# A graph layer in one pass: half of the edge softmax moves ahead of the unit loop's end, half into the chunk loop, and ScalarE takes part of the last pass's sums of squares

## The chip, the cores and the metric

One NeuronCore of a Trainium2 chip runs the kernel. The metric is the device time of one execution in microseconds (us). Engines: TensorE (PE), VectorE (DVE), ScalarE (ACT), GpSimd (POOL) and SyncE (SP), which only issues DMAs here. The 16 DMA engines are shared by the queues of SP, ACT and POOL.

## The reference

`x` has 100,000 nodes of 64 features; 50,000 edges `src -> dst` are sorted by `dst` and have 16 attributes each. There are 4 heads of 16 features.

```python
h = relu(layernorm(x))                            # layer input
h = h @ W_node                                    # [N, 64], as heads [N, 4, 16]
a_src = einsum('nhd,hd->nh', h, attn_src); a_dst = einsum('nhd,hd->nh', h, attn_dst)
attn = leaky_relu(a_src[src] + a_dst[dst] + edge_attr @ W_edge, 0.2)
m = zeros.at[dst].max(attn)                       # at least 0
attn = exp(attn - m[dst])
attn = attn / (zeros.at[dst].add(attn)[dst] + 1e-8)
out = zeros.at[dst].add(h[src] * attn)
y = out + h
result = x + layernorm(y) * ln_gamma + ln_beta
```

## The kernel before

**Units.** The 100,000 nodes are 56 units (NU) of 1792 rows: 128 partitions with U = 14 rows each. The edges are 394 tiles (NT) of 127 edges and one edge shared with the neighbour; the source rows of 14 tiles are one of 29 gathered units (SU), which GpSimd fetches one indirect DMA per tile into `rows`. The unit loop goes over all 85 units (UNITS) in a written-out `order`: from node unit 8 on, a gathered unit follows every fourth node unit, the other 17 gathered units come last. In step q VectorE runs `measure(q + 3)` (row statistics) and `scale(q)`, ScalarE `relu_root(q + 2)` and `copy_turned(q + 1)`, TensorE `turn(q + 1)` (transposes) and `project(q)` (times the weights). Node units store their rows in `nodes_h` and their scores in `nodes_a`.

**The node search.** A destination's score must reach its edges. Ten groups of blocks (GROUPS) of one-hot matrices `hot` are built from `step_dst` and multiplied with scores fetched from `nodes_a`; `halves` says at which q which of 22 half groups runs: before at q = 28, 32, ... 64 and then 69 to 80. The found scores go out to `step_a`. GpSimd fetches the scores for a group between its gathers at `fetch_at`, and after the last gather the destinations' scores `a_dst` (four indirect DMAs), which first wait for all of `found_stored`.

**The softmax.** After the unit loop: TensorE turns the source scores, VectorE adds edge, source and destination scores, applies the slope, and finds running maxima along each line of 128 edges both ways (`peak`, `peak_r`; `linked` marks edges with an equal destination). TensorE turns the line ends, VectorE scans over the lines (`line_f`, `line_r`), TensorE turns them back (`ends_b`), `arguments(g)` subtracts the maxima, `exponents(g)` and `copy_weights(g)` on ScalarE give the weights in `rows[..., F:G]`. All of that for 4 groups (GR) of 128 tiles.

**The chunk loop.** 30 chunks of mostly 14 tiles. For chunk c ScalarE's `match_keys(c)` makes the 0/1 matrices `same` from keys that SyncE loads (`load_keys`), VectorE's `terms(c)` multiplies rows by weights, TensorE's `take_tails(c)` gives the sums that leave a tile, `scan_tails(c)` runs them on, `turn_carry(c)`, `copy_carry(c)` and a DMA (`place_carry`) bring them back as a row, `take_sums(c)` sums each tile, `divide(c)` divides and takes the mean off, and GpSimd scatters each tile into `out`, which `clear_out` has set to zero before.

**The last pass.** Per node unit SyncE loads `y_h`, `y_agg` (from `out`) and `y_x`. VectorE: `finish(u)`, `invert(u + 2)`, `add_sums(u + 4)`, `sum_squares(u + 3)`. ScalarE: `root_y(u + 2)`, `scale_y(u + 1)`, `square(u + 4)`, `store(u)`. `y_sq` has one buffer, so a square waits for the reduction ahead of it.

Engines wait for each other by semaphores; each engine runs its instructions in the order written.

## Time and profile before

| what | value |
|---|---|
| device time, median of 3 runs | 1201.81 us (1201.62 to 1204.31) |
| profiled execution, its own time | 1201.13 us |
| its span, first to last instruction | 1199.3 us |
| VectorE / GpSimd / ScalarE / TensorE busy | 81% / 68% / 66% / 53% of the span |
| mean granted TensorE clock | 0.652 of full speed |
| bytes moved by DMA | 281 MB, 235 GB/s over the span |

In the order of time the span has the unit loop (to 553 us), the softmax and the first chunks (to 617 us), the steady chunk loop (to 863 us) and the last pass. The busy shares are averages over these. A row of the timeline merges equal instructions that follow each other; its bracket tells how long the engine was idle before it, and what ended that.

### The profile page before, as it was taken

To read this page: it belongs to the slowest core of one execution; us is meant where nothing else is said; L and a number is where in the kernel's file an instruction comes from. 1 tells how busy PE (TensorE), PEld (TensorE's weight loads), DVE (VectorE), ACT (ScalarE), POOL (GpSimd) and SP (SyncE) were. 2 spreads that over 40 slices of the span, in tenths; PEclk is the share of its full clock that TensorE was granted. 3 is DMA by queue.
4 is the path that set the end of the run, shared out by engine and by line. 5 is a ranking of instruction groups with operands and counts; after the bars stand their busy time and mean duration, and the time that the engine had idled before them with its cause. 6 is when DMAs were issued, how large, how long until landed. Compare 5 with 4: busy or idle time off the path is not lost.

```text
span 1199.3 us, 18405 instructions
## 1 busy us (share of the span) xinstructions
PE 637.7 (53%) x5077; PEld 615.7 (51%) x5077; DVE 966.6 (81%) x2999; ACT 794.3 (66%) x2760; POOL 816.6 (68%) x820
## 2 busy tenths in 40 slices
PE   2558877677676756743489999999700000000000
PEld 2557777676666756743379999999700000000000
DVE  4899988988988968969735666566569999999997
ACT  5469998787687844542476666666157767677674
POOL 5777777577777777771147777777776777767730
PEclk9769998787887866777555555555555555555555
DMA  4458897788888789936523333333279999999994
GB/s 111 148 156 269 277 315 223 263 285 288 278 282 296 233 279 360 342 89 200 154 101 113 113 130 125 112 113 117 60 264 349 342 358 349 345 354 347 345 343 155
DMA packets 157238, 281.41 MB, mean 235 GB/s; under 512 B 33356, under 2 KB 90085, under 8 KB 157136
## 3 DMA queue, kind: packets, MB, share of 16 engines
q1 hardware_dynamic: 110354, 185.81, 46.2%
q10 hardware_dynamic: 20126, 67.03, 15.4%
q0 software_dynamic: 26656, 27.40, 8.7%
q8 instruction: 41, 0.67, 0.2%
q14 instruction: 61, 0.50, 0.1%
HBM read 188.05 MB, written 94.79 MB: 236 GB/s over the span
## 4 chain that ended last, share of the span: by engine, by line
DVE 42%; PE 25%; ACT 11%; POOL 8%; DMA 6%; issue 6%; SPq 1%; ACTq 0%; DVEq 0%; POOLq 0%
POOL rows L563 7%; PE psC L820 7%; ACT relu_row L859 7%; PE psT L802 7%; PE psH L820 7%; DVE stats L1068 5%; DVE y_out L1408 5%; DVE y_var L1392 4%; DVE h_row L1098 3%; DMA x_in<-in_x_dram 2%; DVE hot L1189 2%; DMA out_dram<-y_out 2%; DMA y_agg<-out_dram 2%; DVE psT L1404 1%; DVE psX L1387 1%
## 5 line engine op out<-in xcount | busy, mean ns | idle before, releaser
L597 POOL DMA_INDIRECT out_dram<-rows,scatter_idx x394 | 412.9, 1048 | 191.9 <-issue 129.0
L563 POOL DMA_INDIRECT rows<-in_x_dram,src_idx x394 | 379.9, 964 | 126.5 <-issue 118.9
L859 ACT ACTIVATE relu_row<-x_in,shift 128x64 f32<-128x64 f32 x784 | 194.0, 348 | 48.8 <-DVE var L1074 48.8
L631 PE MATMUL psT<-ident,relu_row 128*128 128x128 f32 x589 | 100.4, 322 | 98.0 <-ACT relu L852 86.1
L631 PEld LDWEIGHTS psT<-ident,relu_row 128*128 128x128 f32 x589 | 81.1, 167 | 109.6 <-issue 97.3
L958 ACT ACTIVATE same<-key_rows,less_key 128x128 f32<-128x128 f32 x394 | 118.2, 386 | 23.4 <-DVE linked L1292 23.4
L1068 DVE BATCH_NORM_STATS2 stats<-x_in 128x6 f32<-128x64 f32 x784 | 104.2, 210 | 8.6 <-DMA x_in<-in_x_dram 8.6
L859 ACT ACTIVATE relu_row<-rows,shift 128x64 f32<-128x64 f32 x394 | 97.4, 340 | 16.4 <-DVE var L1074 14.8
L642 PE MATMUL psC<-w_pair,relu 128*128 128x136 f32 (+1 forms) x672 | 104.5, 321 | 0.0
L642 PE MATMUL psH<-w_pair,relu 128*128 128x136 f32 (+1 forms) x674 | 102.0, 314 | 0.0
L642 PEld LDWEIGHTS psC<-w_pair,relu 128*128 128x128 f32 x672 | 101.2, 232 | 0.0
L642 PEld LDWEIGHTS psH<-w_pair,relu 128*128 128x128 f32 x674 | 98.5, 226 | 0.1
L802 PEld LDWEIGHTS psT<-same,rows 128*68 128x68 f32 x788 | 92.9, 233 | 1.7 <-DVE rows L1315 1.7
L802 PE MATMUL psT<-same,rows 128*68 128x1 f32 x788 | 92.4, 251 | 1.3 <-DVE rows L1315 1.3
L820 PE MATMUL psC<-rows,same 128*128 128x68 f32 x404 | 90.0, 423 | 1.8 <-DMA rows<-carry_row 1.8
L820 PEld LDWEIGHTS psC<-rows,same 128*128 128x128 f32 x404 | 87.9, 333 | 2.3 <-DMA rows<-carry_row 2.3
L820 PE MATMUL psH<-rows,same 128*128 128x68 f32 x384 | 85.7, 423 | 2.2 <-DMA rows<-carry_row 1.9
L820 PEld LDWEIGHTS psH<-rows,same 128*128 128x128 f32 x384 | 83.6, 333 | 2.9 <-DMA rows<-carry_row 2.2
L852 ACT COPY relu<-psT 128x896 f32<-128x896 f32 (+1 forms) x85 | 75.5, 888 | 10.6 <-PE psT L631 9.1
L942 ACT COPY carry_row<-psT 14x68 f32<-14x68 f32 (+3 forms) x30 | 6.1, 205 | 106.3 <-PE psT L810 106.3
L1392 DVE TENSOR_REDUCE y_var<-y_sq 128x14 f32<-128x896 f32 x56 | 60.4, 1078 | 1.1 <-ACT y_sq L985 1.1
L1068 DVE BATCH_NORM_STATS2 stats<-rows 128x6 f32<-128x64 f32 x394 | 52.4, 209 | 1.8 <-DMA rows<-in_x_dram,src_idx 1.8
(198 smaller groups left out, 1379.8 us busy)
## 6 DMA issues: line engine op xcount, KB each, us to landing
hot<-step_dst ACTq DMA_DIRECT2D x58, 512.0 KB
x_in<-in_x_dram SPq DMA_DIRECT2D x55, 448.0 KB
nodes_h<-h_row SPq DMA_DIRECT2D x55, 448.0 KB
out_dram<-zeros SPq DMA_DIRECT2D x55, 448.0 KB
y_h<-nodes_h SPq DMA_DIRECT2D x55, 448.0 KB, 6.3
y_agg<-out_dram SPq DMA_DIRECT2D x55, 448.0 KB, 7.3
y_x<-in_x_dram SPq DMA_DIRECT2D x55, 448.0 KB, 5.2
out_dram<-y_out ACTq DMA_DIRECT2D x55, 448.0 KB, 6.8
```

Of the source, the lines that this page charges most:

```text
L563: nc.gpsimd.indirect_dma_start(out=to, out_offset=None, in_=table, in_offset=bass.IndirectOffsetOnAxis(ap=index, axis=0)).then_inc(done, 16)
L597: nc.gpsimd.indirect_dma_start(out=out[:, :], out_offset=bass.IndirectOffsetOnAxis(ap=scatter_idx[:, j:j + 1], axis=0), in_=rows[:, j, 0:F ...
L631: last = nc.tensor.transpose(psT[:, m * P:(m + 1) * P], flat(relu_row[:, q % 2, 2 * m:2 * m + 2, :]), ident[:, :])
L642: last = nc.tensor.matmul((psH, psC)[q % 2][:, col:col + (end - first) * G], relu[:, q % 2, m * P:(m + 1) * P], w_pair[:, side, first:end] ...
L802: last = nc.tensor.matmul(psT[0:G, U * (c % 2) + j:U * (c % 2) + j + 1], rows[:, chunk_at[c] + j, :], same[:, c % SAME_SLOTS, j, P - 1:P], ...
L820: last = nc.tensor.matmul((psC, psH)[c % 2][:, at_col(j):at_col(j) + G], same[:, c % SAME_SLOTS, j, :], rows[:, chunk_at[c] + j, :], start ...
L852: nc.scalar.copy(relu[:, q % 2, 0:n], psT[:, 0:n]).then_inc(turned_copied, 1)
L859: last = nc.scalar.activation(relu_row[:, q % 2, j, :], unit_slot(q)[:, j, :], ACT.Relu, bias=shift[:, q % 4, j:j + 1], scale=2.0)
L958: last = nc.scalar.activation(at[:, j, :], key_rows[:, c % KEY_SLOTS, j, :], ACT.Abs, bias=less_key[:, a + j:a + j + 1])
L1068: last = V.bn_stats(stats[:, s, j, :], at[:, j, :])
L1392: V.tensor_reduce(y_var[:, u % 2, :], y_sq[:, :, :], AX.X, ALU.add).then_inc(y_var_ready, 1)
L1408: V.tensor_tensor(y_out[:, u % 2], y_rows(u), y_x[:, s], ALU.add).then_inc(y_done, 1)
```

## The change

- `order` is plain: all node units, then all gathered units. `halves` become q = 28, 31, ... 55 and 60 to 71, `fetch_at` earlier to match.
- The four `a_dst` fetches move ahead of GpSimd's last 30 gathers (`DST_AT = 25`), with their wait for the search's results.
- The softmax is cut into two parts of 256 and 138 tiles. Part 0 runs between the units 75 to 82 (`SOFT_AT = 76`), together with weights, keys, terms and tails of chunks 0 and 1. Part 1 runs inside the chunk loop behind chunks 2 to 13. Since part 0's maxima can't know part 1's, one edge set across the border is mended by a factor: `lower_carry`, `raise_fall`, `spread_fall`, and a multiply in `scan_tails` of the first chunk of part 1 (SECOND). Chunks are cut at the border: there is a chunk of 4 tiles in the middle, and a last one of 12.
- `clear_out` keeps the same number of clears: every fourth node unit, then paced by scaled units, the last 20 behind `load_keys(1)`.
- Last pass: of a unit's 14 rows ScalarE squares 9 in one instruction for VectorE's reduction, and 5 one by one with `accum_out` (`BY_ACT = 5`).
- Several buffers move; key slots shift by one.

The core of the diff:

```diff
-    order = []
-    for u in range(NU):
-        order.append(u)
-        if u >= 8 and u % 4 == 0:
-            order.append(NU + u // 4 - 2)
-    order += [v for v in range(NU, UNITS) if v not in order]
+    order = list(range(UNITS))
-    halves = {28 + 4 * n if n < 10 else 59 + n: n for n in range(2 * GROUPS + 2)}
+    halves = {28 + 3 * n if n < 10 else 50 + n: n for n in range(2 * GROUPS + 2)}
-    fetch_at = {4: [0], 7: [1], 10: [2], 14: [3], 17: [4], 21: [5, 6], 22: [7], 24: [8], 26: [9]}
+    fetch_at = {4: [0], 6: [1], 9: [2], 12: [3], 15: [4], 18: [5], 19: [6, 7], 20: [8], 21: [9]}
-    LINK_AT = 81
+    DST_AT = 25
+    BY_ACT = 5
+    SOFT_AT = 76
...
-            late = NU - 14
+            late = NU - 20
             for u in range(cleared, late):
                 if u % 2 == 0:
-                    sp.wait_ge(block_done, 36 + (u - cleared) * (BLOCKS - 40) // (late - cleared))
+                    sp.wait_ge(scaled, NU + 1 + (u - cleared) * 17 // (late - cleared))
...
             def load_keys(c):
+                if c == 0:
+                    sp.wait_ge(scores_ready, 1)
                 if c == 2:
-                    sp.wait_ge(peaks_ready, 1)
+                    sp.wait_ge(scaled, UNITS)
```

GpSimd, between the gathers:

```diff
+                if s == DST_AT:
+                    for k in range(2):
+                        pool.wait_ge(found_stored[k], 16 * ((GROUPS + 1 - k) // 2))
+                    for g in range(GR):
+                        fetch(a_dst[:, g].rearrange("p h c -> p (h c)"), step_a[:, :], last_step[:, g:g + 1], a_dst_in)
```

TensorE in the unit loop:

```diff
+                if q == SOFT_AT:
+                    turn_sources(0)
+                if q == SOFT_AT + 1:
+                    turn_peaks(0)
+                if q == SOFT_AT + 2:
+                    turn_lines(0)
+                if q == SOFT_AT + 4:
+                    turn_weights(0)
+                    turn_weights(1)
+                    take_tails(0)
+                if q == SOFT_AT + 5:
+                    turn_carry(0)
+                if q == SOFT_AT + 6:
+                    take_tails(1)
```

TensorE in the chunk loop:

```diff
+                if c == 3:
+                    turn_sources(1)
+                if c == 5:
+                    turn_peaks(1)
+                if c == 7:
+                    turn_lines(1)
+                if c == 11:
+                    turn_weights(2)
+                    turn_weights(3)
+                if c == 13:
+                    spread_fall()
```

ScalarE in the unit loop:

```diff
+                if q == SOFT_AT + 4:
+                    match_keys(0)
+                if q == SOFT_AT + 5:
+                    copy_carry(0)
+                    match_keys(1)
...
+                if q == SOFT_AT + 3:
+                    for g in range(HALF):
+                        exponents(g)
+                    for g in range(HALF):
+                        copy_weights(g)
```

ScalarE in the chunk loop:

```diff
                 copy_carry(c)
+                if c == 9:
+                    exponents(2)
+                    exponents(3)
+                    raise_fall()
+                if c == 12:
+                    copy_weights(2)
+                    copy_weights(3)
```

VectorE in the unit loop:

```diff
+                if q == SOFT_AT - 1:
+                    link_segments(0)
+                if q == SOFT_AT:
+                    add_destinations()
+                    part_scores(0)
+                if q == SOFT_AT + 1:
+                    part_lines(0)
+                if q == SOFT_AT + 2:
+                    part_tops(0)
+                    for g in range(HALF):
+                        arguments(g)
+                if q == SOFT_AT + 4:
+                    V.memset(carry[0:G, 0:1], 0.0)
+                    terms(0)
+                    terms(1)
+                    scan_tails(0)
+                if q == SOFT_AT + 6:
+                    scan_tails(1)
```

VectorE in the chunk loop, behind `divide(c)`:

```diff
+                if c == 2:
+                    link_segments(1)
+                if c == 3:
+                    part_scores(1)
+                if c == 5:
+                    part_lines(1)
+                    lower_carry()
+                if c == 7:
+                    part_tops(1)
+                    arguments(2)
+                if c == 8:
+                    arguments(3)
```

The last pass, on ScalarE and on VectorE:

```diff
             def square(u):
                 act.wait_ge(y_ready, u + 1)
                 act.wait_ge(y_var_ready, u) if u else None
-                nc.scalar.square(flat(y_sq[:, :, :]), y_sums(u)).then_inc(y_squared, 1)
+                n = U - BY_ACT
+                nc.scalar.square(flat(y_sq[:, 0:n, :]), y_sums(u)[:, 0:n * F]).then_inc(y_squared, 1)
+                if u:
+                    act.wait_ge(y_rest_squared, u)
+                if u >= 2:
+                    act.wait_ge(y_std_ready, u - 1)
+                for r in range(n, U):
+                    last = nc.scalar.activation(y_sq[:, r, :], y_sums(u)[:, r * F:(r + 1) * F], ACT.Square,
+                                                accum_out=y_var[:, u % 2, r:r + 1])
+                last.then_inc(y_rest_squared, 1)
...
-                V.tensor_reduce(y_var[:, u % 2, :], y_sq[:, :, :], AX.X, ALU.add).then_inc(y_var_ready, 1)
+                V.tensor_reduce(y_var[:, u % 2, 0:U - BY_ACT], y_sq[:, 0:U - BY_ACT, :], AX.X, ALU.add).then_inc(y_var_ready, 1)
```

The new functions of the softmax hold the old code for a part of 2 groups: `part_scores(k)` copies or adds source scores, applies the slope and makes both scans of maxima; `part_lines(k)` scans over the lines; `part_tops(k)` takes the larger of the two scans and copies `ends_b`; `add_destinations()` adds `a_dst` to `e_score` for all four groups at once; `turn_sources(k)` is 8 transposes, `turn_peaks(k)` and `turn_lines(k)` 4 each.

## Rows read from the trace of the kernel before

**Rows 1.** Busy time of each engine in three stretches (PE, PEld, DVE, ACT, POOL, clock, DMA).
```profile
539.00:617.00 78.00, 35.09 (x234) 30.51 (x232) 55.57 (x124) 35.87 (x100) 12.95 (x13) 0.60 0.52 154
617.00:863.00 246.00, 244.15 (x1486) 243.72 (x1485) 146.46 (x314) 147.98 (x393) 188.19 (x185) 0.50 0.32 109
890.00:1166.00 276.00, 0.00 (x0) 0.00 (x0) 270.36 (x301) 195.59 (x796) 196.13 (x183) 0.50 0.98 343
```

**Rows 2.** Timeline from the last gather to the steady chunk loop (start, duration).
```profile
539.40 0.94 POOL L563 DMA_INDIRECT rows<-in_x_dram,src_idx  x1 [0.30 <-issue]
...
553.18 0.30 DVE L1091 TENSOR_TENSOR rows<-psH,rstd 128x136 f32<-128x136 f32 x1 [0.27 <-DVE rstd L1082]
...
587.48 1.12 PE L794 MATMUL psH<-ident,score 128*128 128x128 f32 x4 [1.07 <-ACT score L928]
...
616.50 6.22 PE L820 MATMUL psC<-rows,same 128*128 128x68 f32 x28
```

**Rows 3.** Timeline of GpSimd, the last scatter.
```profile
1152.36 0.98 POOL L597 DMA_INDIRECT out_dram<-rows,scatter_idx  x1 [0.30 <-issue]
```

**Rows 4.** Two units' reciprocals in VectorE's timeline; line 1082 in two stretches (one per unit).
```profile
68.93 0.23 DVE L1082 RECIPROCAL rstd<-std 128x14 f32<-128x14 f32 x1
...
73.09 0.23 DVE L1082 RECIPROCAL rstd<-std 128x14 f32<-128x14 f32 x1
...
187.00:352.00 165.00, 6.77 (x29) 0.83 0.86 275
...
423.00:544.00 121.00, 2.79 (x12) 0.69 0.79 261
```

**Rows 5.** Timeline, what softmax and unit instructions take.
```profile
535.85 3.45 ACT L859 ACTIVATE relu_row<-rows,shift 128x64 f32<-128x64 f32 x14
...
562.04 4.42 DVE L1287 TENSOR_TENSOR_SCAN peak<-linked,score 128x2048 f32<-128x2048 f32 x1
...
577.85 1.14 DVE L1305 SCALAR_TENSOR_TENSOR linked<-same_last,ends_b,linked 128x128 f32<-128x128 f32 x4
579.02 0.69 DVE L1308 TENSOR_TENSOR score<-score,linked 128x512 f32<-128x512 f32 x1
579.75 0.63 ACT L926 ACTIVATE score<-score 128x512 f32<-128x512 f32 x1 [2.48 <-DVE score L1308]
```

**Rows 6.** Timeline of one cycle of the chunk loop.
```profile
702.47 0.23 DVE L1324 TENSOR_TENSOR_SCAN carry<-whole_b,carry,psT 68x14 f32<-68x14 f32 x1
705.96 0.32 PE L810 MATMUL psT<-ident,carry 68*14 68x68 f32 x1
...
706.43 4.19 ACT L958 ACTIVATE same<-key_rows,less_key 128x128 f32<-128x128 f32 x14
...
710.66 1.70 ACT L961 ACTIVATE same<-same 128x1792 f32<-128x1792 f32 x1
...
715.22 0.32 PE L810 MATMUL psT<-ident,carry 68*14 68x68 f32 x1
```

**Rows 7.** Timeline of one cycle of the last pass, VectorE, then ScalarE.
```profile
1003.12 1.10 DVE L1387 TENSOR_TENSOR psT<-y_h,y_agg 128x896 f32<-128x896 f32 x1
1004.13 1.08 DVE L1392 TENSOR_REDUCE y_var<-y_sq 128x14 f32<-128x896 f32 x1
...
1008.61 1.10 DVE L1387 TENSOR_TENSOR psC<-y_h,y_agg 128x896 f32<-128x896 f32 x1
...
1000.82 2.93 ACT L996 ACTIVATE psC<-psC,y_rstd 128x64 f32<-128x64 f32 x14
1005.30 0.92 ACT L985 ACTIVATE y_sq<-psT 128x896 f32<-128x896 f32 x1 [1.55 <-DVE y_var L1392]
```

**Rows 8.** VectorE's timeline, an accumulating instruction and its second part.
```profile
53.98 0.08 DVE L1135 DVE_READ_ACCUMULATOR junk<-psX,count 128x1 f32 x1
54.10 0.75 DVE L1133 TENSOR_SCALAR_CACHE_REDUCE junk<-psX,count_f 128x512 bf16<-128x512 f32 x1
```

**Rows 9.** Busy time by stretch at the start of the last pass (columns of rows 1).
```profile
868.00:880.00 12.00, 0.00 (x0) 0.00 (x0) 5.38 (x9) 2.20 (x2) 9.07 (x10) 0.50 1.01 390
```

More of the change, by code:

```diff
@@ L581, in _ @@
                           a_step_in[t % NODE_SLOTS])
-            for k in range(2):
-                pool.wait_ge(found_stored[k], 16 * ((GROUPS + 1 - k) // 2))
-            for g in range(GR):
-                fetch(a_dst[:, g].rearrange("p h c -> p (h c)"), step_a[:, :], last_step[:, g:g + 1], a_dst_in)
             def chunk_out(c):
@@ L751, in _, with soft, turn_sources @@
             last.then_inc(src_turned, 1)
+            def soft(k):
+                return (psX, psT)[k]
+            def turn_sources(k):
+                if k == 0:
+                    pe.wait_ge(found_copied, GROUPS)
+                    pe.wait_ge(scaled, place[NU + (PART - 1) // U] + 1)
+                else:
+                    pe.wait_ge(turned_copied, UNITS)
+                    pe.wait_ge(scaled, UNITS)
+                for g in range(HALF * k, HALF * (k + 1)):
+                    n = min(P, NT - P * g)
+                    for h in range(H):
+                        at = BANK * (g % HALF) + h * P
+                        last = nc.tensor.transpose(soft(k)[0:n, at:at + P], rows[:, P * g:P * g + n, F + h], ident[:, :])
+                last.then_inc(a_src_turned, 1)
@@ new lines, in turn_weights, with spread_fall @@
+            def turn_weights(g):
+                pe.wait_ge(weights_ready, g + 1)
+                for h in range(H):
+                    at = BANK * (g % HALF) + h * P
+                    last = nc.tensor.transpose(soft(g // HALF)[:, at:at + P], score[:, g % HALF, h, :], ident[:, :])
+                last.then_inc(weights_turned, 1)
+            def spread_fall():
+                pe.wait_ge(fall_raised, 1)
+                pe.wait_ge(weights_back, GR)
+                nc.tensor.matmul(psT[0:G, 0:1], sel[0:H, :], fall[0:H, 1:2], start=True, stop=True).then_inc(fall_spread, 1)
@@ new lines, in take_tails, with turn_carry @@
+            def take_tails(c):
+                pe.wait_ge(terms_ready, c + 1)
+                pe.wait_ge(same_ready, c + 1)
+                for j in range(chunks[c]):
+                    last = nc.tensor.matmul(psX[0:G, U * (c % 2) + j:U * (c % 2) + j + 1], rows[:, chunk_at[c] + j, :],
+                                            same[:, c % SAME_SLOTS, j, P - 1:P], start=True, stop=True)
+                last.then_inc(tails_ready, 1)
+            def turn_carry(c):
+                a, n = chunk_at[c], chunks[c]
+                pe.wait_ge(carry_ready, c + 1)
+                if c == 0:
+                    pe.wait_ge(weights_back, HALF)
+                nc.tensor.transpose(psX[0:n, BANK + G * (c % 2):BANK + G * (c % 2 + 1)], carry[0:G, a:a + n],
+                                    ident[0:G, 0:G]).then_inc(carry_turned, 1)
@@ new lines, in take_sums @@
+            def take_sums(c):
+                if c == 0:
+                    pe.wait_ge(scaled, UNITS)
+                pe.wait_ge(carry_back[c % 2], 16 * (c // 2 + 1))
+                pe.wait_ge(divided, c - 1) if c >= 2 else None
+                for j in range(chunks[c]):
+                    last = nc.tensor.matmul((psC, psH)[c % 2][:, at_col(j):at_col(j) + G], same[:, c % SAME_SLOTS, j, :],
+                                            rows[:, chunk_at[c] + j, :], start=True, stop=True)
+                last.then_inc(summed, 1)
@@ L813, in take_sums @@
-            def take_sums(c):
-                if c == 1:
-                    pe.wait_ge(weights_back, GR)
-                pe.wait_ge(carry_back[c % 2], 16 * (c // 2 + 1))
-                pe.wait_ge(divided, c - 1) if c >= 2 else None
-                for j in range(chunks[c]):
-                    last = nc.tensor.matmul((psC, psH)[c % 2][:, at_col(j):at_col(j) + G], same[:, c % SAME_SLOTS, j, :],
-                                            rows[:, chunk_at[c] + j, :], start=True, stop=True)
-                last.then_inc(summed, 1)
@@ L974, in _ @@
-            exponents(3)
-            copy_weights(3)
             match_keys(3)
@@ new lines, in arguments @@
+            def arguments(g):
+                dve.wait_ge(tops_ready, g // HALF + 1)
+                at = top[:, g % HALF]
+                for ends, same_end in ((0, same_first), (1, same_last)):
+                    for h in range(H):
+                        last = V.scalar_tensor_tensor(at[:, h, :], same_end[:, g % HALF, :], ends_b[:, ends, g % HALF, h:h + 1],
+                                                      at[:, h, :], ALU.mult, ALU.max)
+                    link(last)
+                V.tensor_tensor(score[:, g % HALF], score[:, g % HALF], at, ALU.subtract).then_inc(args_ready, 1)
```

384 lines of the change are left out of this document (183 added, 201 removed).

## The prediction

> **What bounds the kernel now.** I read the stages first, then the joins between them, then one cycle of each loop. The stage table [rows 1] shows three regimes. From 617 to 863 us TensorE is busy 244 of 246 us at a granted clock of 0.50: the chunk loop is TensorE's. From 890 to 1166 us VectorE is busy 270 of 276 us: the last pass is VectorE's, with the DMA engines at a share of 0.98 beside it. Between 539 and 617 us no engine is full. The timeline [rows 2] shows what that stretch is: the last gather starts at 539.40, the last unit is scaled at 553.18, a group of softmax weights is still being turned at 587.48, and the steady run of 28 matmul rows per chunk (14 tiles) begins at 616.50. The softmax stands there with TensorE and GpSimd nearly idle. GpSimd's scatters end at 1152.36 [rows 3], before the last unit's loads have to start, so scattering is not the bound and an earlier first scatter alone buys nothing.
>
> I sum against the profiled execution: 1201.1 us, span 1199.3 and 1.8 around it, 0.7 below the median of the runs shown (1201.8).
>
> **Part A, the first softmax half moves into the unit loop.** It removes most of the 539 to 617 stretch. What takes its place depends on when the loop can end.
>
> When does the node search end? A unit costs VectorE 4.16 us from one reciprocal to the next [rows 4]; a gathered unit some 0.2 less. From 187 to 352 us, 28 units and seven halves of the search take 165 us, so a half costs (165 - 28 x 4.16) / 7 = 6.9 us, some 2.2 of it waiting. The order no longer mixes gathered units in, and halves come every third unit, so counting from unit 28 at 187 us: 30 units with ten halves, 125 + 69 = 194, to 381; two bare units, to 389; then twelve units with twelve halves. In the row from 423 to 544 us twelve such units take 121 us. About 10 us of that is a wait which the earlier fetch of node scores removes, and gathered units are the shorter ones; I take 116. Unit 72 starts near 505 (limits 496 and 516). GpSimd has then long passed its 26th group of gathers: 30 gathers at 0.94 + 0.30 us [rows 2] before 539 is 501 or 502. So the four destination fetches, now put ahead of the last 30 gathers, wait a few us for the search, land near 513, and the last gather near 550.
>
> What is left on VectorE from unit 72: four units and the first link, 18 us, to 523. At unit 76 the destinations and half the scores. A 512-wide operation takes 0.69 and a 2048-wide scan 4.42 [rows 5], so one of 2048 columns takes some 2.3 and one of 1024 some 1.2: 2.3 + 1.3 + 1.2 + two scans of 2.2, with links 9.8, and the unit 4: 537. Unit 77 with the line scans: 542. Unit 78 carries tops and arguments, 1.3 + 2 x (2.3 + 0.7) [rows 5], 7.4 with waits, and the unit, 553; unit 79 to 557. From here the engines wait for each other in turn. ScalarE exponentiates after its own share of a unit: a table load and twice 0.63 [rows 5] and a small zeroing, then TensorE turns the weights, ScalarE copies them and matches chunk 0's keys (0.3 a tile [rows 6] and a short second step), TensorE takes tails, and only then comes the turn of unit 81. Followed instruction by instruction this costs 3 + 4 + 1 us of VectorE time at unit 80, and at units 81 and 82 ScalarE becomes the limit: chunk 1's keys, some 3.5, stand ahead of a unit whose fourteen activations alone are 3.45 [rows 5], and TensorE's projection behind it. The last unit is scaled at about 587, against 553 before.
>
> From the last unit to the steady run: load_keys(2) may only start now and takes some 5 us, and ScalarE then matches two chunks at 4.19 + 1.70 each [rows 6], 17 us, then the tails: a cycle of 9.26 (705.96 to 715.22) less sums of 6.2 leaves 3.1. 20.5 in all. The steady run begins at 587 + 20.5 = 607.5, not 616.5. **A = -9**; from -26 (no mutual waiting, unit 72 at 496) to +6 (unit 72 at 516 and the first nodes slowed by loads).
>
> The rest of A's edits I cost at nothing. The clears that SyncE now paces by scaled units are as many bytes, under the search as before; the last twenty, queued behind load_keys(1), are 9 MB, some 27 us at 340 GB/s, over near 545 and so ahead of the first scatter, which waits for them; if the search ran late they would still have the 35 us of units 76 to 84. place_carry(0) now stands ahead of load_keys(2) on SyncE, which waits for the last unit anyway. The key slots and the moved buffers change no instruction.
>
> **Part B, the second half goes into the chunk loop.** TensorE has no free time there, so each of its instructions adds: 8 + 8 transposes of 128 columns at 0.28 (four in 1.12 [rows 2]), four of peaks and four of lines at 0.2 to 0.25, one spread: 6 us. VectorE has slack: the tail scan at 702.47 is ready 3.0 us before the turn that ends it [rows 6] at 705.96. Behind chunk 3 stands part_scores, 7.6 us (half of the same rows): turn_carry(5), and all behind it on TensorE, come 4.6 late. Behind chunk 7 tops and arguments(2), 4.6: 1.6 late. Chunk 8's arguments(3) costs VectorE 3.1, just 0.1 or 0.2 over its own slack, but ScalarE's exponents(3) at chunk 9 waits for it: it becomes ready 8 us after the chunk's start, when ScalarE would usually have finished matching (5.9 us, idle 3.2 of each 9.26). Matching chunk 11's keys then ends at 15 where its tails want it at 9.4: 5.6 late. The four-tile chunk in the middle breaks the rhythm once, about 1, and a last chunk of 12 tiles leaves a longer division behind it, about 1. 6 + 4.6 + 1.6 + 0.2 + 5.6 + 2: **B = +20**; lower bound 8 (TensorE's own instructions and the odd chunks alone), upper 28.
>
> **Part C, the last pass.** One cycle of VectorE is 1003.12 to 1008.61, 5.49 us [rows 7]. The reduction of 896 columns takes 1.08; over 576 it saves 320 columns at about 1 ns, 0.33, so 5.16. ScalarE is busy 5.49 - 1.55 = 3.94 of the cycle. Its square of nine rows saves about 0.25; five squares with sums are added. No accumulating ScalarE instruction is in the trace. Lower bound of its price: the 14 scalings take 2.93, 0.21 each, and the square needs no per-partition operand, so 0.13. VectorE's accumulating form shows a second instruction of 0.08, with the next instruction starting 0.12 after it [rows 8]; upper bound, a whole further ScalarE operation of 0.21, making 0.42. I take 0.13 + 0.12 = 0.25, near VectorE's row because the second instruction does the same thing there: ScalarE then needs 3.69 + 1.25 = 4.94, below 5.16. Root and scaling read sums of an earlier unit, so they don't wait. The loop binds on ScalarE only from 0.29 a row on. 53 cycles at 0.33 give 17.5, less 1.5 for the start, where the squares stand on the path: **C = -16**. Bounds: 0.42 a row makes 5.79 a cycle, +16; the full relief -18.
>
> ScalarE: Activation LUTs (section What ACT_TABLE_LOAD costs) in the Trainium skill puts an activation with immediates at 186 ns plus 0.833 ns a column, with 93 ns of overlap between neighbours. By it a bare row here would cost about 146 ns, and with VectorE's 0.12 the row would be 0.27, still under 0.29; the trace's square of 896 columns (0.92) fits it.
>
> Sum: 1201.1 - 9 + 20 - 16 = **1196 us**.
>
> **Rivals.**
> 1. *The transfers take the last pass's relief.* The DMA share there is already 0.98 at 343 GB/s, and a cycle of 5.16 wants some 365. Against it: from 868 to 880 us the same loads run at 390 GB/s [rows 9], VectorE hardly waits for one, and each y_agg load is issued two cycles before its use. If it holds, C = -2: 1210. The HBM Reference in the Trainium skill (section Specifications) gives some 358 GB/s as a core's share when both cores of a pair stream, and about 425 for one alone. The first figure would make this rival true; with one core in use and 390 measured, the second is the one that applies. Chance 0.12.
> 2. *The sums on ScalarE cost more than its slack* (other side: slower). From 0.36 a row on the pass is no faster than before; at 0.42 it is 16 us longer: 1201 - 9 + 20 + 16 = 1228. At 0.33 to 0.36: 1203 to 1212. For it: an unseen instruction pair; against: VectorE's pair. Chance 0.17.
> 3. *The node search ends late.* Unit 72 at 516 delays a_dst, VectorE and all behind it: A = +6, time 1211. For it: the DMA engines are nearly full while the halves run. Chance 0.13.
> 4. *The joins interlock less than I followed*: the loop ends near 573 and A = -23; with B and C as above 1182. The same time comes if exponents(3) finds its arguments earlier and part_scores is hidden. For it: VectorE's own work alone would end there. Chance 0.22.
>
> Forecast 0.36, its own range 1189 to 1203. Over the cases: 0.22 + 0.27 of the forecast's share + 0.03 of combinations is faster than 1198 = 0.52; within 0.3% (1198 to 1205.4, about what can be told from no change) 0.17, from the forecast's upper part and mild forms of rivals 1 to 3; slower 0.31. Range 1175 to 1218: it takes in rivals 1, 3 and 4 and the mild form of 2, and leaves out 2's worst and the case that A and B both come out best.
>
> **What the changed profile would show.** A: last scaling of gathered rows near 587, first run of 28 summing rows near 607, a_dst fetches near 504 to 508 with a wait ahead of them. B: that run's span 20 us longer for the same tiles, with TensorE idle after chunk 3's sums and before chunk 11's tails. C: VectorE cycle 5.16, ScalarE idle still a few tenths per cycle, a second instruction of about 0.1 behind each summing square. Wrong if the clock in the chunk loop rises above 0.50 (the loop would shrink to VectorE's 5.9 a chunk), if ScalarE has no idle time in the last pass, or if y_agg's landing passes two cycles.

## The result, and the profile after

The changed kernel takes **1187.92 us** (median of 4 runs, 1186.06 to 1190.5) against 1202.57 for the kernel before beside it: a ratio of 0.9883, interval 0.9862 to 0.9903. The profiled execution took 1189.02 us, its span 1187.2. The forecast was 5 us of gain; the measured gain is 12 us between the two profiled executions and 14.6 between the medians.

Busy time by stretch after the change (columns of [rows 1]), cut at the new borders: the softmax stretch, the steady chunk loop, the last pass.

```profile
539.00:599.00 60.00, 34.01 (x229) 32.24 (x227) 29.73 (x117) 42.07 (x123) 14.70 (x14) 0.64 0.42 136
599.00:863.00 264.00, 248.98 (x1502) 246.36 (x1503) 165.00 (x358) 151.35 (x401) 198.20 (x190) 0.50 0.30 103
890.00:1154.00 264.00, 0.00 (x0) 0.00 (x0) 251.98 (x298) 231.16 (x1281) 177.92 (x175) 0.50 0.99 356
```

The chunk loop is still TensorE's, but is now idle for 15 of its 264 us, where it was idle for 2 of 246. In the last pass VectorE, 270 of 276 us busy before, is busy 252 of 264: it has begun to wait.

The three joints in the timeline, which answer to [rows 2] and, for the units' reciprocals, [rows 4]:

```profile
377.83 0.23 DVE L1164 RECIPROCAL rstd<-std 128x14 f32<-128x14 f32 x1
...
388.63 0.23 DVE L1164 RECIPROCAL rstd<-std 128x14 f32<-128x14 f32 x1
...
497.34 0.23 DVE L1164 RECIPROCAL rstd<-std 128x14 f32<-128x14 f32 x1
497.52 0.95 POOL L582 DMA_INDIRECT a_dst<-step_a,last_step  x1 [2.98 <-DMA step_a<-found_row]
...
557.52 0.22 DVE L1403 TENSOR_TENSOR_SCAN carry<-whole_b,carry,psX 68x6 f32<-68x6 f32 x1 [3.96 <-PE psX L828]
562.12 1.21 DVE L1173 TENSOR_TENSOR rows<-psH,rstd 128x476 f32<-128x476 f32 x2 [1.63 <-PE psH L662]
575.37 1.21 DVE L1173 TENSOR_TENSOR rows<-psH,rstd 128x476 f32<-128x476 f32 x2 [7.95 <-PE psH L662]
578.76 0.30 DVE L1173 TENSOR_TENSOR rows<-psH,rstd 128x136 f32<-128x136 f32 x1
583.62 4.20 ACT L1000 ACTIVATE same<-key_rows,less_key 128x128 f32<-128x128 f32 x14 [2.65 <-DMA key_rows<-key_table]
598.92 4.33 PE L848 MATMUL psC<-rows,same 128*128 128x68 f32 x19
```

Unit 58 starts at 377.8, unit 60 at 388.6, unit 72 at 497.3 (forecast 381, 389, 505), the last unit is scaled at 578.76 (587), the steady run starts at 598.92 (607.5; before 616.50). The steady run comes **17.6 us** earlier: that is part A.

Most of the 8 us by which unit 72 came early lies in the twelve units with the last twelve half groups: 108.7 us from unit 60 to unit 72. Before, the stretch of [rows 4] from 423 to 544 us, 121 us, holds the same work. VectorE is busy 93.2 us in the one and 94.3 us in the other, so the difference is waiting. The waits of VectorE, before (423 to 544 us; us in total, times, longest):

```profile
DVE partial L1178 <- ACT split L871: 10.8, 2, 8.9
DVE more_hot L1189 <- DMA more_hot<-step_dst: 6.2, 4, 4.1
DVE hot L1189 <- DMA hot<-step_dst: 3.5, 4, 2.0
DVE split L1184 <- ACT split L875: 3.4, 5, 0.7
DVE stats L1068 <- DMA rows<-in_x_dram,src_idx: 1.8, 1, 1.8
```

and after (388.6 to 497.3 us):

```profile
DVE more_hot L1271 <- DMA more_hot<-step_dst: 6.7, 4, 4.3
DVE split L1266 <- ACT split L936: 3.4, 5, 0.7
DVE hot L1271 <- DMA hot<-step_dst: 1.5, 1, 1.5
DVE rows L1173 <- PE psC L662: 0.4, 1, 0.4
```

The wait of 10.8 us for split scores, which are made from the fetched node scores, is gone whole. A wait of 1.8 us for gathered rows is gone as well, and the waits for one-hot input fell from 9.7 to 8.2 us.

From the start of the steady run to the first addition of sums the kernel takes 271.8 us (870.70 - 598.92), before 253.6: **18.1 us** for part B. Its waits on TensorE and the one on ScalarE behind the last of them:

```profile
629.64 0.28 PE L838 MATMUL psX<-ident,carry 68*14 68x68 f32 x1 [4.26 <-DVE carry L1403]
669.31 0.28 PE L838 MATMUL psX<-ident,carry 68*14 68x68 f32 x1 [0.89 <-DVE carry L1403]
676.74 0.63 ACT L966 ACTIVATE score<-score 128x512 f32<-128x512 f32 x1 [4.72 <-DVE score L1384]
683.66 3.30 PE L828 MATMUL psX<-same,rows 128*68 128x1 f32 x28 [4.74 <-ACT same L1004]
```

The forecast had 4.6, 1.6 and 5.6 for the three of TensorE. From the first addition to the end it is 316.5 us, before 329.2: **12.7 us** for part C between these two traces. One cycle of the last pass, with two of the five summing squares (compare [rows 7, 8]), and the way of one y_out slot: written at 988.67, its store issued at 992.11, written again at 999.25:

```profile
988.67 1.09 DVE L1541 TENSOR_TENSOR y_out<-psH,y_x 128x896 f32<-128x896 f32 x1
...
989.89 1.10 DVE L1520 TENSOR_TENSOR psH<-y_h,y_agg 128x896 f32<-128x896 f32 x1
990.90 0.74 DVE L1525 TENSOR_REDUCE y_var<-y_sq 128x9 f32<-128x576 f32 x1
...
991.74 0.65 ACT L1056 ACTIVATE y_sq<-psH 128x576 f32<-128x576 f32 x1 [0.45 <-DVE y_var L1525]
...
992.11 0.34 ACTq L1082 DMA_DIRECT2D out_dram<-y_out  x1
...
992.28 0.22 ACT L1062 ACTIVATE y_sq<-psH 128x64 f32<-128x64 f32 x1
992.39 0.20 ACT L1062 ACTIVATION_READ_ACCUMULATOR y_sq<-psH 128x1 f32 x1
992.48 0.23 ACT L1062 ACTIVATE y_sq<-psH 128x64 f32<-128x64 f32 x1
...
995.04 1.10 DVE L1520 TENSOR_TENSOR psX<-y_h,y_agg 128x896 f32<-128x896 f32 x1
...
999.25 1.09 DVE L1541 TENSOR_TENSOR y_out<-psT,y_x 128x896 f32<-128x896 f32 x1 [0.31 <-DMA out_dram<-y_out]
```

The undisturbed cycle is 989.89 to 995.04, 5.15 us, as forecast (5.16). A summing square and its reading of the accumulator overlap: the next row starts 0.20 us later, below the 0.25 taken. But the mean of the cycles is 5.33 to 5.36, and the last line says why: there are two slots for y_out, and VectorE waits for the store of two units back. The slot's way is 3.44 us from the start of the write to the issue of the store and 7.1 us from there to the next write. That is 10.6 us where two undisturbed cycles are 10.3. In the 3.44 us stand the write itself, 1.09, and 2.35 us in which the store waits behind other work in ScalarE's queue. Before, two cycles were 11.0 us, longer than that way.

### The profile page after: what moved, and what is told of

Same layout as the page of the kernel before. It is cut to its first block, busy times and chain, and to the rows that moved or that the text cites. A ratio compares the mean times of both kernels' runs of the same rounds, so it can differ in the third digit from the quotient of the medians.

```text
span 1187.2 us, 19109 instructions
## 1 busy us (share of the span) xinstructions
PE 647.0 (54%) x5079; PEld 626.6 (53%) x5079; DVE 948.8 (80%) x3020; ACT 838.8 (71%) x3323; POOL 814.2 (69%) x820
## 4 chain that ended last, share of the span: by engine, by line
DVE 38%; PE 23%; DMA 16%; ACT 15%; issue 6%; ACTq 1%; SPq 1%; DVEq 0%
DMA out_dram<-y_out 9%; ACT relu_row L920 9%; PE psC L848 6%; PE psH L848 6%; DVE stats L1150 5%; PE psX L828 5%; DVE y_out L1541 3%; DMA x_in<-in_x_dram 3%; DVE hot L1271 3%; DVE y_var L1525 2%; PE psT L651 2%; PE psC L662 2%; DVE h_row L1180 2%; DVE rows L1173 2%; ACT same L1000 1%
## 5 line engine op out<-in xcount | busy, mean ns | idle before, releaser
L617 POOL DMA_INDIRECT out_dram<-rows,scatter_idx x394 | 408.0, 1035 | 174.4 <-issue 122.9
L651 PE MATMUL psT<-ident,relu_row 128*128 128x128 f32 x589 | 104.3, 331 | 96.4 <-ACT relu L913 84.7
L651 PEld LDWEIGHTS psT<-ident,relu_row 128*128 128x128 f32 x589 | 84.3, 172 | 106.8 <-issue 94.2
L1150 DVE BATCH_NORM_STATS2 stats<-x_in 128x6 f32<-128x64 f32 x784 | 104.2, 209 | 10.4 <-DMA x_in<-in_x_dram 10.2
L662 PE MATMUL psC<-w_pair,relu 128*128 128x136 f32 (+1 forms) x672 | 110.9, 333 | 0.0
L662 PEld LDWEIGHTS psC<-w_pair,relu 128*128 128x128 f32 x672 | 108.3, 246 | 0.0
L828 PEld LDWEIGHTS psX<-same,rows 128*68 128x68 f32 x788 | 92.0, 231 | 12.9 <-issue 12.7
L828 PE MATMUL psX<-same,rows 128*68 128x1 f32 x788 | 91.8, 250 | 11.4 <-ACT same L1004 11.2
L913 ACT COPY relu<-psT 128x896 f32<-128x896 f32 (+1 forms) x85 | 75.5, 889 | 13.1 <-PE psT L651 10.6
L987 ACT COPY carry_row<-psX 14x68 f32<-14x68 f32 (+4 forms) x30 | 6.1, 203 | 108.7 <-PE psX L838 108.7
L1180 DVE TENSOR_TENSOR h_row<-psH,rstd 128x448 f32<-128x448 f32 x56 | 32.4, 619 | 21.0 <-issue 14.5
```

Source lines behind the costliest of these rows:

```text
L617: nc.gpsimd.indirect_dma_start(out=out[:, :], out_offset=bass.IndirectOffsetOnAxis(ap=scatter_idx[:, j:j + 1], axis=0), in_=rows[:, j, 0:F ...
L651: last = nc.tensor.transpose(psT[:, m * P:(m + 1) * P], flat(relu_row[:, q % 2, 2 * m:2 * m + 2, :]), ident[:, :])
L662: last = nc.tensor.matmul((psH, psC)[q % 2][:, col:col + (end - first) * G], relu[:, q % 2, m * P:(m + 1) * P], w_pair[:, side, first:end] ...
L828: last = nc.tensor.matmul(psX[0:G, U * (c % 2) + j:U * (c % 2) + j + 1], rows[:, chunk_at[c] + j, :], same[:, c % SAME_SLOTS, j, P - 1:P], ...
L913: nc.scalar.copy(relu[:, q % 2, 0:n], psT[:, 0:n]).then_inc(turned_copied, 1)
L1150: last = V.bn_stats(stats[:, s, j, :], at[:, j, :])
```

## The experiments

Each run is told by its median and by its ratio to the kernel before on the same chip, with the 95% interval; 0.001 is 1.2 us. Two runs on one chip are compared by their medians, others by their ratios. "Pass" is the time from the first addition of sums to the end, "loop" that from the steady run to the first addition.

**The changed kernel again.** 

> The changed kernel unaltered, to stand beside the others on the same chip. Both theories: about 0.988 of the kernel before, 1188 us.

1186.8 us, 0.9875 (0.9858 to 0.9892); pass 317.6. This is the base for the others.

**The last pass alone taken back.**
```diff
-    BY_ACT = 5
+    BY_ACT = 0
```
(with the summing squares and their semaphore gone)

> The changed kernel with the last pass of the kernel before: ScalarE squares all fourteen rows, VectorE sums all fourteen; the softmax as changed. Theory 1 (the parts of the change add up, and the last pass is worth the 12.7 us that the two traces show): 12 to 14 us slower than the changed kernel, about 1200.5 us, with 329 us from the first addition of sums to the end. Rival (the 12.7 us come from another alignment of loads and stores after the softmax, not from the sums): under 6 us slower, below 1194 us.

1195.16 us, 0.9946 (0.9929 to 0.9964): 8.4 us slower than the changed kernel on that chip, between the two expectations. Its pass takes 325.9 us, 8.3 more than in the run above. It is the same code as in the kernel before, yet 3.3 us shorter than the 329.2 there: VectorE waits 5.3 us for the first aggregated rows instead of 7.6, and 1.4 us for stores instead of 2.1. So some 3 of the 12.7 us read from the two traces are not the sums. Another trace with the last pass of the kernel before, that of the schedule alone further down, has 326.4: the 329.2 was the longest of its kind.

This run is also parts A and B without C. Their terms, -9 and +20, made the kernel 11 us slower; it is 6 us faster than the kernel before (0.9946).

**The last pass alone done**, on the kernel before.
```diff
-                V.tensor_reduce(y_var[:, u % 2, :], y_sq[:, :, :], AX.X, ALU.add).then_inc(y_var_ready, 1)
+                V.tensor_reduce(y_var[:, u % 2, 0:U - BY_ACT], y_sq[:, 0:U - BY_ACT, :], AX.X, ALU.add).then_inc(y_var_ready, 1)
```
(and `square` and `root_y` of the changed kernel)

> The kernel before with only the last pass changed: ScalarE squares five rows with their sums. Theory 1 (independent parts): 12 to 14 us faster than the kernel before, about 1189 us, a ratio near 0.989, which means that the softmax change as a whole is worth about nothing. By the terms of the forecast it would be 16 us faster, 1186. Rival (the pass is held up by its transfers, and gains only where it starts elsewhere): under 6 us faster, above 1196 us.

1190.68 us, 0.9906 (0.9884 to 0.9928), 10.2 us faster (11.3 by the ratio), again between the two expectations; pass 321.4, 7.7 shorter. Within the intervals the parts add up, but C is worth 8 to 11 us, not 16. In this run VectorE waits 12.5 us for stores from 880 to 1160 us.

**A third slot for y_out.** It lies in memory that the units have left.
```diff
-    act.dma_start(dram, flat(y_out[part, u % 2])[:, 0:n]).then_inc(y_stored[u % 2], 16)
+    act.dma_start(dram, flat(out_slot(u))[part, 0:n]).then_inc(y_stored[u % 3], 16)
...
-    if u >= 2:
-        dve.wait_ge(y_stored[u % 2], landed(u % 2, u - 2, 2))
+    if u >= 3:
+        dve.wait_ge(y_stored[u % 3], landed(u % 3, u - 3, 3))
```


> The changed kernel with a third slot for the last pass's output tile, so that VectorE's addition of x waits for the store of three units back, not of two. Theory 1 (the missing 3 to 4 us of the last pass are the 9.8 us of waits for that store): 5 to 9 us faster than the changed kernel, 1179 to 1183 us, mean cycle 5.15 to 5.2 us, no wait for the store left. Rival (the DMA engines, at a share of 0.99 to 1.00 there, are the bound): the wait moves to the loads of aggregated rows, and the time changes by under 2 us.

1178.7 us, 0.9818 (0.9804 to 0.9832): 8.1 us faster than the changed kernel (6.8 by the ratios), as the first theory had it. Waits of VectorE from 900 to 1130 us in the changed kernel (us in total, times, longest):

```profile
DVE y_out L1541 <- DMA out_dram<-y_out: 8.5, 17, 1.4
```

Its busy times in that stretch (columns of [rows 1]):

```profile
900.00:1130.00 230.00, 0.00 (x0) 0.00 (x0) 218.92 (x259) 202.26 (x1123) 171.65 (x169) 0.50 1.00 363
```

With three slots VectorE has no wait in that stretch, and its busy times are:

```profile
900.00:1130.00 230.00, 0.00 (x0) 0.00 (x0) 226.99 (x269) 209.49 (x1159) 162.91 (x165) 0.50 1.01 376
```

The DMA share is 1.00 and 1.01, but 363 GB/s became 376. The full share had not been a bound; each store just came back too late for a two-slot ring. The mean cycle is 5.15, the pass 308.5. (The traced execution is the shortest of its five: it starts unit 72 already 6.9 us earlier than the trace of the changed kernel, with the same code up to there, so only its pass can be compared.)

**Three slots without the sums**, the two edits `BY_ACT = 0` and `u % 3` together. 

> The changed kernel with the third output slot but without ScalarE's sums (the last pass otherwise as before). Theory 1 (with fourteen rows summed on VectorE a cycle is VectorE's own 5.49 us and hardly waits for a store, so the third slot gives nothing there; with it, the sums on ScalarE are worth the full 16 to 18 us that the forecast had): within 2 us of the run without sums, about 1194 us, and 15 to 18 us slower than the run with three slots and sums, 1178.7 us. Rival (the third slot is worth as much here as beside the sums, 8 us): 1187 us, and the sums stay worth 8 us.

1191.85 us, 0.9933 (0.9920 to 0.9946). This can't be told from the run without sums and with two slots (0.9929 to 0.9964), and the two passes are alike, 326.2 and 325.9: beside fourteen rows on VectorE a third slot gives nothing that these runs show. Its pass of 326.2 us stands against 308.5 with the sums: **17.6 us** between the two traces, the full relief that part C had summed. The times give less, 13.8 us by the ratios (0.9933 - 0.9818), give or take 2.3, short of the 15 to 18 expected; the loop of this trace was 3.7 us shorter than the other's, with the same code. So three slots keep some 14 to 18 us of relief, two slots 8 to 11. Busy times:

```profile
900.00:1130.00 230.00, 0.00 (x0) 0.00 (x0) 227.13 (x252) 165.14 (x671) 176.37 (x166) 0.50 0.99 353
```

VectorE is as full as with the sums, in longer cycles.

**The last two node fetches late again.**
```diff
-    fetch_at = {..., 19: [6, 7], 20: [8], 21: [9]}
+    fetch_at = {..., 19: [6, 7], 24: [8, 9]}
```


> The changed kernel with the last two fetches of node scores back behind the gathers of unit 24 of the gathered rows, at about 474 us instead of 422, so that the search's groups 8 and 9 wait for them as group 8 and 9 did in the kernel before. Theory 1 (what the forecast mis-sized in part A is the worth of this earlier fetch: it took 5 us of the 121 us off, the traces show 12): TensorE waits some 15 us for the first of the two, unit 72 starts 8 to 15 us later (505 to 512 us), the destination fetches with it, and the kernel is 8 to 15 us slower than the changed one, 1195 to 1202 us. Rival (the units got shorter for other reasons, the few steps of the last halves and rows that are gathered; the search has slack): unit 72 under 4 us later and the kernel within 3 us of the changed one.

1209.14 us, 1.0076 (1.0052 to 1.0101), more than expected: some 24 us slower than the changed kernel by the ratios. TensorE's wait, and the destination fetches behind it:

```profile
479.28 1.13 PE L727 MATMUL psX<-ident,a_step 128*128 128x128 f32 x4 [30.98 <-DMA a_step<-nodes_a,step_node]
...
519.41 0.95 POOL L582 DMA_INDIRECT a_dst<-step_a,last_step  x1 [23.31 <-DMA step_a<-found_row]
```

VectorE waited 27.0 us for it; unit 72 starts 22.0 us later than in the changed kernel, the last unit is scaled 21.3 later, the first addition comes 20.7 later. So the start of unit 72 passes to the end of the loop one for one, and nothing in the loops takes it up. (The profiled execution ended 18 us later than the changed kernel's; its pass was 2.6 us shorter, 313.9.) This is the mechanism of rival 3, made real by 22 us. The 8 to 15 us expected were too low: the wait came out at 31 us, for the 15 taken.

**The changed schedule of units, search and fetches alone**, on the kernel before.
```diff
-    halves = {28 + 4 * n if n < 10 else 59 + n: n for n in range(2 * GROUPS + 2)}
+    halves = {28 + 3 * n if n < 10 else 50 + n: n for n in range(2 * GROUPS + 2)}
```
(and `order` and `fetch_at` of the changed kernel)

> The kernel before with the changed kernel's order of units, times of the search's halves and fetches of node scores, and nothing else: the softmax stays behind the loop. Theory 1 (what made unit 72 start near 497 us in the changed kernel is this schedule alone, and it is worth something only together with the softmax inside the loop, since the last gather goes on to 539 us): unit 72 starts at 493 to 500 us, the last unit is scaled at 551 to 555 us as before, and the kernel takes 1198 to 1203 us. Rival (the early search is worth time by itself, and the softmax move is then worth less than the 18 us of part A): 4 us or more faster than the kernel before.

1196.17 us, 0.9966 (0.9956 to 0.9976), 3.7 us faster (4.1 by the ratio). The first theory was right on the two moments that it named, but its time of 1198 to 1203 us was missed, and the gain is at the rival's mark of 4: the schedule is worth something by itself. Unit 72 starts at 496.7, as in the changed kernel, so its early start is the schedule's alone. The last unit is scaled at 550.7 (553.2 before), since GpSimd's gathers still end at 537 (540 before), and the steady run starts at 614.1, 2.4 us earlier. The other 15 us of part A are not there without the softmax inside the loop.

**The exponentials of group 3 one chunk later.**
```diff
                 if c == 9:
                     exponents(2)
+                if c == 10:
                     exponents(3)
                     raise_fall()
```


> The changed kernel with the exponentials of group 3 and the fall factor one chunk later on ScalarE (behind chunk 10 instead of 9), so that they do not wait for VectorE's arguments. Theory 1 (the 4.74 us in which TensorE waits for chunk 11's matched keys come from that wait on ScalarE): the wait goes, 4 to 5 us faster than the changed kernel, 1183.5 us. Rival (ScalarE is behind in that stretch anyway, or the wait comes back one chunk later behind the turn of the weights): under 1.5 us faster.

1182.24 us, 0.9846 (0.9822 to 0.9871). The 4.74 us wait is gone, the loop takes 266.8 us instead of 271.8, as expected. The times show less, 3.5 us by the ratios, and the intervals overlap, so the trace shows the gain and the times only agree with it.

**The backward peak scan behind chunk 4.**
```diff
+                if c == 4:
+                    scan_back()
                 if c == 5:
                     part_lines(1)
```
(`scan_back` is the second scan of `part_scores`, taken out of it for this half)

> The changed kernel with the second softmax half's backward peak scan moved from behind chunk 3 to behind chunk 4 on VectorE. Theory 1 (VectorE has about 3 us free in each chunk, and only what exceeds it delays TensorE): the wait of 4.26 us ahead of the turn of carry 5 falls to about 2, and one under 1 us appears a chunk later: 2 to 3 us faster, about 1185.5 us. Rival (the delay is given back later in the loop, since ScalarE and the carries are a chunk ahead): same within 1 us.

1188.22 us, 0.9893 (0.9870 to 0.9916): no gain, where the first theory had 2 to 3 us. The loop takes 276.3, 4.5 more. TensorE's lines at the place:

```profile
625.25 0.28 PE L838 MATMUL psX<-ident,carry 68*14 68x68 f32 x1 [2.07 <-DVE carry L1408]
632.16 0.38 PE L796 MATMUL psT<-ident,peak 128*4 128x128 f32 x1 [6.63 <-DVE peak_r L1354]
```

The wait for the carry fell from 4.26 to 2.07, as computed, but the turn of the peaks stands in TensorE's queue ahead of the next tails and now waits for the moved scan. Neither theory had this wait.

**Keys of chunks 0 and 1 matched earlier.**
```diff
-                if q == SOFT_AT + 4:
+                if q == SOFT_AT + 2:
                     match_keys(0)
+                if q == SOFT_AT + 3:
+                    match_keys(1)
                 if q == SOFT_AT + 5:
                     copy_carry(0)
-                    match_keys(1)
```


> The changed kernel with ScalarE matching the keys of chunks 0 and 1 at units 78 and 79, where VectorE's softmax work leaves it idle, instead of at units 80 and 81. Theory 1 (the waits of VectorE at units 80 to 82, 18 us in all, come from ScalarE's matching standing ahead of the units' activations): the last unit is scaled 4 to 8 us earlier, and the kernel is 4 to 8 us faster, 1180 to 1184 us. Rival (the waits are the chain through TensorE, exponentials, weights and tails, and stay where the matching is elsewhere): under 2 us faster.

1173.9 us, 0.9787 (0.9763 to 0.9812), the largest single gain: 10.6 us by the ratios, more than the 4 to 8 expected. The last unit is scaled at 570.1 instead of 578.8. The wait that had been 7.95 us:

```profile
566.71 1.21 DVE L1174 TENSOR_TENSOR rows<-psH,rstd 128x476 f32<-128x476 f32 x2 [3.42 <-PE psH L662]
```

From unit 72 on, VectorE's waits fell from 21.0 us in all to 13.0, and the way from unit 72 to the last scaled unit from 81.4 us to 73.4. So 8 of the 21 us came from ScalarE doing the right work in the wrong place. The steady run starts at 590.6, 8.3 us earlier; the pass of this execution was 2.6 us shorter too.

**Keys of chunks 2 and 3 loaded ahead as well.**
```diff
+        def key_slot(c):
+            return c + 1 if c < 2 else (c - 1) % KEY_SLOTS
...
-            copy_carry(1)
             match_keys(2)
+            copy_carry(1)
...
-            divide(0)
             terms(2)
+            divide(0)
```


> As the one with the early matching, and beside it the keys of chunks 2 and 3 are loaded into the slots that chunks 0 and 1 leave, so that chunk 2 is matched before the last unit is scaled, and VectorE makes the terms of chunk 2 ahead of dividing chunk 0. Theory 1 (the 20.1 us between the last scaled unit and the steady run are the load of keys and two matchings one behind the other): that stretch falls to about 11 us, so 13 to 17 us faster than the changed kernel, 1171 to 1175 us. Rival (the match of chunk 3, which waits for the sums of chunk 1, brings the time back): under 9 us faster, over 1179 us.

1173.91 us, 0.9784 (0.9753 to 0.9814): no faster than the run before it. From the last scaled unit (568.3) to the steady run it takes 15.2 us instead of 20.2, not the 11 expected, and the gain on the changed kernel is 10.9 us by the ratios, between the two expectations. Yet its steady run starts at 583.5 instead of 590.6, and its first addition comes 6.7 us earlier. The pass took 322.2 us instead of 314.0, with more waits for the store (900 to 1130 us):

```profile
DVE y_out L1546 <- DMA out_dram<-y_out: 12.7, 17, 1.4
```

**All four together.** 

> The changed kernel with the third output slot, the exponentials of group 3 one chunk later, the early matching and the keys loaded ahead, together. Theory 1 (the four act in different stages; what the keys ahead gained in the loop, 6.8 us, was lost only to waits for the store, which the third slot ends): 8 + 5 + 8.5 + 7 = 28 us faster than the changed kernel, about 1159 us (1155 to 1162), with 309 us from the first addition of sums to the end. Rival (the transfers bound the last pass, at a share of 0.99 with the scatters nearer): the pass takes 314 us or more, 1165 us or above.

1160.28 us, 0.9657 (0.9629 to 0.9686), the 1159 that was summed. The last unit is scaled at 567.3, the steady run starts at 582.5, the pass takes 309.4. With the third slot the pass no longer takes back what the keys gained (309.4 us, not 322.2); a run with all but the keys was not made.

**Seven rows on ScalarE.**
```diff
-    BY_ACT = 5
+    BY_ACT = 7
```


> As the run with all four, with ScalarE summing seven rows of a unit instead of five. A row moved costs ScalarE 0.195 us less the 0.05 us that it saves in the wide square, and takes 0.066 us off VectorE; ScalarE is idle about 0.3 us of a cycle of 5.15. Theory 1 (two rows use up that idle time exactly): within 2 us of the run with five rows. Rival (ScalarE has more slack than its records show): 5 to 7 us faster. Second rival (the handovers between the two engines need the slack): 3 us or more slower.

1159.03 us, 0.9642 (0.9622 to 0.9662): the same. ScalarE's wait ahead of its square fell from 28.2 us in 52 to 7.9 us in 20; the slack is used up and the mean cycle is 5.14 against 5.16.

**The scan split, with its turns moved along.**
```diff
-                if c == 5:
+                if c == 6:
                     turn_peaks(1)
-                if c == 7:
+                if c == 8:
                     turn_lines(1)
...
+                if c == 4:
+                    scan_back()
-                if c == 5:
+                if c == 6:
                     part_lines(1)
```


> As the run with all four, with the second half's backward peak scan behind chunk 4, and TensorE's turns of the peaks and of the lines and VectorE's line scans one chunk later as well, so that TensorE does not stand at the peaks. Theory 1 (the moved scan alone gained nothing because TensorE's turn of the peaks, which stood ahead of its next tails, waited for it 6.63 us): now both pieces are small, and the kernel is 2 to 4 us faster than the one with all four. Rival (VectorE has no free time for the second piece either): same within 1 us.

1156.68 us, 0.9638 (0.9608 to 0.9668), the lowest median. The loop of its trace is 264.0 us against 267.2 with all four; the medians differ by 3.6 us, but the two intervals overlap, so the gain is shown by the trace, not by the times.

## Why the prediction was off, step by step

The sum was -9 + 20 - 16 = -5 us. The traces show -17.6 + 18.1 - 12.7 = -12.2, and 1201.1 - 12.2 = 1188.9 is the profiled time.

- **Part A, the failed step: "I take 116", "Unit 72 starts near 505".** It starts at 497.3. Up to unit 60 the count held (389 forecast, 388.6). For the next twelve units the row of [rows 4] gave 121, less a wait of 10 is 111. The row's twelve units were gathered ones already, so "gathered units are the shorter ones" takes nothing more off; but the text then took 116 without a row that speaks for the extra 5. Measured: 108.7, and 106.7 to 109.0 in the twelve traces with this code up to unit 72. What went, besides some 10.8 us for node scores, are waits for gathered rows (1.8) and one-hot input (1.5). The schedule alone reproduces it (496.7), and the late fetch shows that a shift of unit 72 goes through whole (22.0 us become 21.3).
- **The rest of A held.** From unit 72 to the last scaled unit 82 us were forecast, 81.4 measured, with the single waits where they were put (3, 4 and 1 us forecast at unit 80, and 3.07, 3.96 and 1.63 measured; ScalarE the limit behind it, 7.95 at unit 82). The 20.5 us from there to the steady run were 20.2; the terms written there, 17 and 3.1, make 20.1. Rival 4 was not what happened, though the loop's end (578.8) came halfway to its 573: the interlock came in full, and what was early was unit 72. It could have been avoided, though, as the early matching shows.
- **Part B held**: 18.1 for 20, and all three waits within an us (4.26 for 4.6, 0.89 for 1.6, 4.74 for 5.6). By the forecast's own row the slack ahead of the turn is 3.26 us, not 3.0 (702.47 + 0.23 to 705.96), which makes the first two 4.3 and 1.3. The cause given for the third, exponents waiting for arguments, is confirmed: moving them took 5.0 us off the loop.
- **Part C, a mis-sized term.** The cycle (5.15 for 5.16) and the price of a row (0.195 us from start to start for 0.25) were right or better, and rival 2 is out. The relief on VectorE was near right as well: with three slots 17.6 us between two traces, 13.8 by the times. Missing was the wait for y_out's slot. The forecast asked if the loads could keep up, and never when the store of two units back would land: such a store takes 7 to 8 us in the chain of waits, 3.4 us pass before it is issued, and two cycles had just become 0.7 us shorter. The sums are worth 8 to 11 us in this kernel, not 16.
- **Rival 1** named the place and the wrong mechanism: the relief was lost to a transfer, but by the depth of a ring, not by bandwidth.
- **What the forecast said of the changed profile**: clock in the loop still 0.50, ScalarE idle a few tenths (0.45) per cycle, y_agg within two cycles (7.4 us to landing for 10.7), all seen. Not as forecast were the destination fetches (497.5 to 502 us, not 504 to 508, though with the wait ahead of them) and the second instruction behind a summing square (0.20 to 0.24 us, overlapping, not 0.1). The 5.9 us a chunk that the text gives VectorE are ScalarE's matching (4.19 + 1.70 in [rows 6]).

Against the sum, A gave 8.6 us more, B 1.9 more and C 3.3 less, 7.2 in all: 1196 became 1189 in the traced execution. Part A is the larger miss also by the times: without C the forecast had 11 us more than before, and the run without sums has 6 less. **Left open:** why the pass of one and the same code, sums on ScalarE and two slots, took between 313.9 and 322.2 us in seven profiled executions. The waits for the store differ with it (7 to 15 us), but what sets a store's landing was not tried apart, nor was a store issued earlier or from another queue, which might shorten the slot's way without a third slot. Why unit 72 starts anywhere from 490.4 to 499.0 us in the twelve traces with the same code up to there is open as well; a single trace's shift of a few us at the steady run proves little by itself.

## What to carry to other kernels

When an engine's cycle gets shorter, check every ring it turns in, stores included: a slot must come back, the wait for the store's issue counted, within slots times the new cycle, and a DMA share of 1.00 doesn't tell whether it can. When a part of the work moves, ask of each engine not only how much it gets but where in its queue it stands; moving ScalarE's matching two units up the queue was worth 10.6 us, as much as all that the sums on ScalarE gained. A term of a sum has to be the row less what is shown to go; the 5 us added here without a row were as large as the whole gain that was forecast.

## What the runs showed of the hardware

- An accumulating ScalarE instruction is two records, 0.22 to 0.25 and 0.20 to 0.24 us, that overlap: rows of 64 columns follow each other every 0.195 us, no slower than a scaling of 64 columns without a sum (0.21 in [rows 7]).
- The DMA engines stood at a share of 0.99 to 1.01 at 353, 363 and 376 GB/s alike. The share says that transfers are under way, not that no more bytes would pass.
- TensorE's granted clock stayed at 0.50 in the chunk loop, the 1.2 GHz level, with the engine busy 249 of 264 us.
